# Ranks counted from both ends of a region, and ScalarE takes three groups of the finishing

## The diff under test

Of the four edges of a partition the first two now get rows counted up from the start of their block, and the last two get rows counted down from its end; so an edge looks at one neighbour and not at three, and two of the sets of matmuls shrink. The rows left free lie in the middle of a block and are cleared there. Seven units of the fifth region move from behind the loop into it (`AT_END` 42 to 35, `UNITS`), ScalarE scales and shifts groups 0, 2 and 4 of the finishing (`ON_SCALAR`), GpSimd scales groups 1 and 3, VectorE scales the others, and the guard against a zero divisor is one operation.

```diff
-FULL = (400, 432, 304, 208, 112, 32)
+FULL = (384, 384, 288, 160, 96, 0)
-         43: ((3, 6, 8, 16),), 44: ((3, 11, 0, 16),), 45: ((3, 11, 0, 16),), 46: ((3, 11, 0, 16),), 47: ((3, 10, 0, 14),),
-         48: ((4, 7, 4, 14),)}
-AT_END = 42
+         43: ((3, 6, 8, 16),), 44: ((3, 12, 0, 16),), 45: ((3, 12, 0, 16),), 46: ((3, 12, 0, 16),), 47: ((3, 7, 0, 9),),
+         48: ((4, 14, 0, 14),)}
+AT_END = 35
-    ON_VECTOR = (1, 3, 5, 6, 7, 8)
+    ON_VECTOR = (5, 6, 7, 8)
+    ON_SCALAR = (0, 2, 4)
+    ON_POOL = (1, 3)
...
                 if isinstance(s, int) and s == 2:
-                    pool.wait_ge(zeroed[0], 16)
+                    pool.wait_ge(zeroed[0], 32)
...
-                    if f > 0 and f - 1 not in ON_VECTOR:
+                    if f - 1 in ON_POOL:
                         stretch(f - 1)
+                    if f in ON_SCALAR:
+                        continue
                     pool.wait_ge(mean_ready, f + len(FINISH) * again + 1)
...
                     pe.matmul(psRank[:, 0:J * NBK], drop_own[:, :], o, start=False, stop=False, skip_group_check=True)
-                    pe.matmul(psRank[:, 0:J * NBK], count_rest[:, :], o, start=False, stop=False, skip_group_check=True)
-                    for j in range(1, J):
-                        m = pe.matmul(rank4[:, 0:j, :], ones_b[:, :], o[:, j:j + 1, :].to_broadcast([P, j, NBK]),
-                                      start=False, stop=False, skip_group_check=True)
+                    for j, rest_ in ((0, count_rest), (2, count_rest_down)):
+                        pe.matmul(rank4[:, j:j + 2, :], rest_[:, :], o[:, j:j + 2, :], start=False, stop=False, skip_group_check=True)
+                    for j, ones in ((0, ones_b), (2, minus_ones)):
+                        m = pe.matmul(rank4[:, j, :], ones[:, :], o[:, j + 1, :], start=False, stop=False, skip_group_check=True)
                     m.then_inc(counted, 1)
...
-                    m = pe.matmul(psRank[:, 0:J * NBK], count_own[:, :], o, start=False, stop=False, skip_group_check=True)
-                    for j in range(J - 1):
-                        m = pe.matmul(rank4[:, j + 1:J, :], ones_b[:, :], o[:, j:j + 1, :].to_broadcast([P, J - 1 - j, NBK]),
-                                      start=False, stop=False, skip_group_check=True)
+                    for j, own, ones in ((0, count_own, ones_b), (2, count_own_down, minus_ones)):
+                        pe.matmul(rank4[:, j:j + 2, :], own[:, :], o[:, j:j + 2, :], start=False, stop=False, skip_group_check=True)
+                        m = pe.matmul(rank4[:, j + 1, :], ones[:, :], o[:, j, :], start=False, stop=False, skip_group_check=True)
                     m.then_inc(rank_made, 1)
...
+            def shift(f, again=0):
+
+                b, n, _ = FINISH[f]
+                q = place(f)
+                act.wait_ge(bias_made, before(f, again, ON_SCALAR) + 1)
+                if f >= ZR or again:
+                    act.wait_ge(out_done[out_place(f)], 16 * outs_before(f, again))
+                for k in range(n):
+                    m = nc.scalar.activation(result(f)[:, k, :], y[q][:, k, :], ACT.Identity, scale=var[:, q, k, :], bias=bias[:, q, k, :])
+                m.then_inc(y_shifted, 1)
...
                 for f in range(len(FINISH)):
                     finish(f, again)
+                    if f - 1 in ON_SCALAR:
+                        shift(f - 1, again)
                     if f > 0:
                         send(f - 1, again)
...
+            nc.vector.scalar_tensor_tensor(out=count_own_down[:, :], in0=ident[:, :], scalar=BIG, in1=earlier[:, :], op0=ALU.mult, op1=ALU.subtract)
+            nc.vector.tensor_scalar(count_rest_down[:, :], count_rest[:, :], -1.0, None, ALU.mult)
+            nc.vector.memset(minus_ones[:, :], -1.0)
...
-                nc.vector.tensor_scalar(fix[:, q, 0:n, :], acc[:, b:b + n, D:D + 1], 0.0, None, ALU.is_le).then_inc(fixed, 1)
-                dve.wait_ge(fixed, m + 1)
-                nc.vector.tensor_tensor(fix[:, q, 0:n, :], acc[:, b:b + n, D:D + 1], fix[:, q, 0:n, :], ALU.add).then_inc(den_added, 1)
+                nc.vector.scalar_tensor_tensor(out=fix[:, q, 0:n, :], in0=acc[:, b:b + n, D:D + 1], scalar=0.0, in1=acc[:, b:b + n, D:D + 1],
+                                               op0=ALU.is_le, op1=ALU.add).then_inc(den_added, 1)
...
+                if f in ON_SCALAR:
+                    dve.wait_ge(rstd_ready, m + 1)
+                    nc.vector.tensor_tensor(bias[:, q, 0:n, :], mean[:, q, 0:n, :], var[:, q, 0:n, :], ALU.mult).then_inc(bias_made, 1)
```

More of the change, by code:

```diff
@@ L65, in node_sums_kernel @@
     GREST = NG - 1 - (GT - 1) * P
-    PART = tuple(NB * sum(CAP[:c]) * P for c in range(PARTS))
-    DUMP = NB * sum(CAP) * P
-    ROWS = DUMP + GE + NG * GE
+    GUARD = NG * GE // 2
+    PART = tuple(GUARD + NB * sum(CAP[:c]) * P for c in range(PARTS))
+    DUMP = GUARD + NB * sum(CAP) * P
+    ROWS = DUMP + GE + GUARD
     LAST_WINDOW = N - P
@@ L124, in node_sums_kernel @@
         count_rest = sb("count_rest", [P, P], BF16)
+        count_own_down = sb("count_own_down", [P, P], BF16)
+        count_rest_down = sb("count_rest_down", [P, P], BF16)
+        minus_ones = sb("minus_ones", [P, P], BF16)
         drop_own = sb("drop_own", [P, P], BF16)
@@ L136, in node_sums_kernel @@
         start_i = sb("start_i", [1, PARTS, NBK], I32)
-        start_f = sb("start_f", [1, PARTS, NBK])
+        start_f = sb("start_f", [1, PARTS, 2, NBK])
         zero = sb("zero", [ZP, max(FULL) * ROW // ZP])
@@ L155, in node_sums_kernel @@
         low_f = sb("low_f", [P, T])
-        counts = sb("counts", [1, PARTS, NB])
-        early = sb("early", [1, NB])
+        counts = sb("counts", [1, PARTS, 2, NB])
+        both = sb("both", [1, PARTS, NB])
+        early = sb("early", [1, 2, NB])
         limits = sb("limits", [1, 2 * PARTS + 2])
@@ L217, in node_sums_kernel @@
         mean = sb("mean", [P, YR + 2, 14, 1])
+        bias = sb("bias", [P, YR + 2, 14, 1])
         sq = sb("sq", [P, 14, D])
@@ L326, in node_sums_kernel @@
         sums_ready = sem("sums_ready")
-        fixed = sem("fixed")
         den_ready = sem("den_ready")
@@ L330, in node_sums_kernel @@
         z_scaled = sem("z_scaled")
+        y_shifted = sem("y_shifted")
+        bias_made = sem("bias_made")
         y_added = sem("y_added")
@@ L462, in outs_before, with before @@
             return sum(n for e, n in each if e < f) + again * sum(n for _, n in each)
-        def scaled_before(f, again, vector):
-            kind = [e for e in range(len(FINISH)) if (e in ON_VECTOR) == vector]
+        CENTRED = tuple(f for f in range(SHARED) if f not in ON_SCALAR)
+        def before(f, again, kind):
             return len([e for e in kind if e < f]) + again * len(kind)
@@ L475, in clear_first @@
             rest = (CAP[0] * P - FULL[0]) * ROW // ZP
-            region = rows_dram[0:PART[1], :].rearrange("(b r) f -> b (r f)", b=NB)
-            eng.dma_start(region[b:b + n, FULL[0] * ROW:].rearrange("b (p f) -> p b f", p=ZP),
+            side = FULL[0] // 2 * ROW
+            region = rows_dram[PART[0]:PART[1], :].rearrange("(b r) f -> b (r f)", b=NB)
+            eng.dma_start(region[b:b + n, side:CAP[0] * P * ROW - side].rearrange("b (p f) -> p b f", p=ZP),
                           zero[:, 0:rest].rearrange("p (a f) -> p a f", a=1).to_broadcast([ZP, n, rest])).then_inc(zeroed[0], 16)
         def clear_first_last(eng):
-            region = rows_dram[0:PART[1], :].rearrange("(b r) f -> b (r f)", b=NB)
-            eng.dma_start(region[NB - 1, 0:FULL[0] * ROW].rearrange("(p f) -> p f", p=ZP), zero[:, 0:FULL[0] * ROW // ZP]).then_inc(zeroed[0], 16)
+            side = FULL[0] // 2 * ROW
+            region = rows_dram[PART[0]:PART[1], :].rearrange("(b r) f -> b (r f)", b=NB)
+            for first in (0, CAP[0] * P * ROW - side):
+                eng.dma_start(region[NB - 1, first:first + side].rearrange("(p f) -> p f", p=ZP), zero[:, 0:side // ZP]).then_inc(zeroed[0], 16)
         block_ = ctx.enter_context(nc.Block())
@@ L565, in clear @@
                 rest = (C - FULL[c]) * ROW // ZP
-                sp.dma_start(region[:, FULL[c] * ROW:].rearrange("b (p f) -> p b f", p=ZP),
+                side = FULL[c] // 2 * ROW
+                sp.dma_start(region[:, side:C * ROW - side].rearrange("b (p f) -> p b f", p=ZP),
                              zero[:, 0:rest].rearrange("p (a f) -> p a f", a=1).to_broadcast([ZP, n, rest])).then_inc(zeroed[c], 16)
-                if isinstance(b, int) and b + n == NB:
-                    sp.dma_start(region[n - 1, 0:FULL[c] * ROW].rearrange("(p f) -> p f", p=ZP), zero[:, 0:FULL[c] * ROW // ZP]).then_inc(zeroed[c], 16)
+                if isinstance(b, int) and b + n == NB and side:
+                    for first in (0, C * ROW - side):
+                        sp.dma_start(region[n - 1, first:first + side].rearrange("(p f) -> p f", p=ZP), zero[:, 0:side // ZP]).then_inc(zeroed[c], 16)
```

(60 more changed lines are left out.)

## The computation

```python
def _L0_gnn_ref(hidden_atom_emb, edge_emb, W1, b1, W2, b2, linear_coef, edge_list):
    hidden_edge_emb = jnp.tanh(edge_emb @ W1 + b1) @ W2 + b2
    msg = hidden_atom_emb[edge_list[:, 1]] * hidden_edge_emb
    attn = jnp.exp(msg @ linear_coef)
    dest = edge_list[:, 0]
    n = hidden_atom_emb.shape[0]
    num = jax.ops.segment_sum(msg * attn, dest, num_segments=n)
    den = jax.ops.segment_sum(jnp.broadcast_to(attn, msg.shape), dest, num_segments=n)
    return jnp.where(den > 0, num / den, num)
edge_index_t = jnp.stack([src, dst], axis=1)
x = _layernorm(x + _L0_gnn_ref(x, edge_attr_64, W1, b1, W2, b2, coef, edge_index_t), axis=-1)
```

## Where the time went without the edit

| | us |
|---|---|
| median of 3 runs | 2111.57 |
| profiled execution, its own time | 2106.56 |
| its span | 2103.7 |
| PE (TensorE) busy | 1806.7 (86%) |
| DVE (VectorE) busy | 1446.7 (69%) |
| ACT (ScalarE) busy | 954.7 (45%) |
| POOL (GpSimd) busy | 1560.1 (74%) |

### One profiled run, no edit

How to read it: one execution, slowest core, us unless ns; L and a number is a source line. 1 busy time by engine, 2 the same in 40 slices (tenths; PEclk the granted TensorE clock), 3 DMA queues, 4 the chain that set the end, 5 groups by cost and what they waited for, 6 DMA issues and landing times.

```text
span 2103.7 us, 52048 instructions
## 1 busy us (share of the span) xinstructions
PE 1806.7 (86%) x15764; PEld 1451.3 (69%) x15764; DVE 1446.7 (69%) x3388; ACT 954.7 (45%) x3767; POOL 1560.1 (74%) x1601
## 2 busy tenths in 40 slices
PE   7877787777889998977789999897989999999794
PEld 5655555445678887855567788785778787888694
DVE  7755555555677777755567787775777687888677
ACT  5644444444444444444444444445444344444335
POOL 4777777777777777777777777777777777777745
PEclk9988878888998999988789999998899899999895
DMA  6633333345555556433355555643566644554462
GB/s 189 164 97 93 104 95 99 101 102 152 142 146 145 157 148 172 112 84 84 85 133 136 153 151 148 161 115 82 151 160 171 176 138 133 151 138 116 114 135 67
DMA packets 317819, 273.49 MB, mean 130 GB/s; under 512 B 134556, under 2 KB 266799, under 8 KB 317659
## 3 DMA queue, kind: packets, MB, share of 16 engines
q1 hardware_dynamic: 250963, 209.08, 39.1%
q0 software_dynamic: 50048, 52.95, 7.9%
q10 hardware_dynamic: 16648, 9.51, 1.7%
HBM read 186.66 MB, written 84.70 MB: 129 GB/s over the span
## 4 chain that ended last, share of the span: by engine, by line
POOL 49%; PE 20%; issue 18%; DMA 5%; DVE 4%; ACT 3%; SPq 1%; POOLq 0%; DVEq 0%; ACTq 0%
POOL scattered_rows L638 48%; PE bank L815 5%; DMA scattered_rows<-rows,slot 4%; PE bank L749 3%; PE bank L836 2%; PE bank L766 2%; PE bank L759 2%; ACT rows L920 1%; PE bank L732 1%; PE bank L716 1%; PE bank L740 1%; DMA win<-in_x 1%; PE bank L747 1%; PE bank L713 1%; ACT sq L989 1%
## 5 line engine op out<-in xcount | busy, mean ns | idle before, releaser
L638 POOL DMA_INDIRECT scattered_rows<-rows,slot x1564 | 1517.0, 970 | 495.2 <-issue 463.4
L1181 DVE TENSOR_REDUCE slot<-bank 128x4 uint32<-128x396 f32 x391 | 221.4, 566 | 456.2 <-DMA scattered_rows<-rows,slot 417.9
L815 PEld LDWEIGHTS bank<-back_all,index_f 128*128 128x128 f32 x3388 | 413.9, 196 | 16.4 <-issue 9.1
L815 PE MATMUL bank<-back_all,index_f 128*128 128x65 f32 x3388 | 410.5, 276 | 6.0 <-DVE acc L1230 6.0
L920 ACT ACTIVATE rows<-rows 128x64 f32<-128x64 f32 x1564 | 411.6, 337 | 0.1
L929 ACT COPY xg<-bank 128x256 f32<-128x256 f32 x391 | 145.9, 373 | 538.2 <-PE bank L759 504.1
L937 ACT COPY edT<-bank 128x256 f32<-128x256 f32 x391 | 143.6, 367 | 509.4 <-PE bank L740 504.0
L713 PE MATMUL bank<-hot,drop_own 128*128 128x396 bf16 x391 | 139.0, 355 | 209.0 <-DVE slot L1181 208.6
L749 PE MATMUL bank<-W2d,h 128*128 128x128 f32 x1564 | 308.5, 325 | 0.0
L766 PE MATMUL bank<-edT,W1d 128*128 128x256 f32 x782 | 281.7, 444 | 3.6 <-ACT edT L937 3.6
L749 PEld LDWEIGHTS bank<-W2d,h 128*128 128x128 f32 x1564 | 228.7, 211 | 53.6 <-issue 14.0
(11 more groups left out here) (128 smaller groups left out, 2694.1 us busy)
## 6 DMA issues: line engine op xcount, KB each, us to landing
ed<-in_edge_attr SPq DMA_DIRECT2D x390, 128.0 KB
rel_all<-relative_dst SPq DMA_DIRECT2D x194, 256.0 KB
back_all<-scattered_rows SPq DMA_DIRECT2D x98, 330.0 KB
scattered_rows<-rows,slot POOLq DMA_INDIRECT x1564
back_all<-scattered_rows SPq DMA_DIRECT2D x49, 264.0 KB, 3.5
win<-in_x SPq DMA_DIRECT2D x391, 32.0 KB
back_all<-scattered_rows SPq DMA_DIRECT2D x49, 198.0 KB, 4.1
scattered_rows<-zero ACTq DMA_DIRECT2D x14, 433.1 KB
```

Of the source, the lines that this page charges most:

```text
L638: nc.gpsimd.indirect_dma_start(out=rows_dram[:, :], out_offset=bass.IndirectOffsetOnAxis(ap=slot[:, v, j:j + 1], axis=0), in_=rows[:, v, j ...
L815: m = pe.matmul(psSums[un.half][:, b * ACC:(b + 1) * ACC], pick0[un.c][:, un.pick, b * CAP[un.c] + k, :], back0[un.c][:, un.v, b, k, 0:ACC ...
L1181: nc.vector.tensor_reduce(slot[:, u, :], psRank[:, 0:J * NBK].rearrange("p (j b) -> p j b", j=J), AX.X, ALU.max).then_inc(slot_ready, 1)
```

## Measured

About level: a run takes 0.21% more time than it did.

The change made the kernel 0.21% slower: the ratio to the kernel before is 1.0021, with a 95% interval of 1.0013 to 1.0029. The medians of the same comparison are 2112.26 us after (12 runs, 2107.15 to 2116.47) and 2107.12 us before (12 runs, 2104.88 to 2112.99). The span of the profiled execution went from 2103.7 to 2109.9 us, and the mean granted TensorE clock over it from 0.907 to 0.867.

The account below looks back on a forecast made before the run. GpSimd was taken to bound the kernel to the end of the edge loop, TensorE to set the pace behind it. From 2111.6 us, -7.0 for the moved pairs and +0.5 for loss gave 2105 us, range 2100 to 2110.

Parts of the forecast that it names:

- net zero: In the finishing: two shifts nearly hidden, each pair of groups about 0.5 us shorter, the third shift costing about 1.5 us.
- The third shift: In the finishing: the shift of the fifth group, ahead of the short last groups, costs about 1.5 us.
- The way that was named for a slower kernel: In the finishing: three shifts unhidden at 3.7 us each, +11 us, giving 2116 us; chance of slower 0.07.
- The moved units: Behind the loop: two of twelve pairs of sums, 3.49 us each, move into the loop, 7.0 us less.
- The loss in the loop: Last seven steps: 28 returning matmuls take 3.4 us against 7 times 0.6 us saved; 0.5 us of loss kept.
- the saved matmuls are off the path: In the loop: two thirds of 363 us of TensorE matmuls go, 0.6 us a step, without changing the time.

## Review

### Why the prediction was wrong

Forecast were 2105 us with a range of 2100 to 2110, and a chance of 0.79 of faster. That was a gain of 6.5 us, reckoned from 2111.57 us. The kernel got 0.21% slower (1.0021, interval 1.0013 to 1.0029), 2112.26 us for 2107.12.

**The main cause is the shifts on ScalarE, and the step that failed is their net zero.** A shift is the last scaling and shifting of the rows of one group, which ScalarE took over for three groups of the finishing. The forecast had two of them nearly hidden, with 0.5 us won in each of two pairs of groups by less work elsewhere, and 1.5 us paid for the third, and called the sum zero. With the three shifts alone put back on VectorE and GpSimd, the kernel took 2104.20 us, a ratio of 0.9978 (0.9968 to 0.9988): the shifts cost 0.43%, about 9 us, and without them the change would have been a gain of 0.22%. (With the moved units put back as well, the shifts cost 0.26%, 5.5 us, by 1.0038 against 1.0012; the finishing was longer by 8.2 us there too, in one execution of each.) The profile says how. From the first squares of the finishing to the end, the kernel took 58.9 us before, 65.5 changed, and 57.1 with the shifts put back: 8.4 us. Two terms were mis-sized:

- A shift was priced at 3.7 us, by the 0.26 us of the scaling of message rows in the loop. It measured 4.65 us: one operation takes 424 ns where the scaling and the squares take 337 and 332, and fourteen in a row come one each 0.33 us. The scaling row was the wrong neighbour: four scalings in a row take 1.05 us, about 0.24 us apart, but they have one operand for each partition where the shift has two. The Trainium skill, page "ScalarE: Activation LUTs", section "What ACT_TABLE_LOAD costs", gives about 93 ns for each such pointer operand and lets operations back to back overlap by as much. The trace agrees, with 424 less 332 ns for the second operand, and 0.33 us apart.
- The room was taken as one sum, from the period of two groups (16.24 us) less two runs of squares (4.76 us each), 6.7 us. ScalarE's free time stands in pieces, one in front of the squares of each group: 2.6 to 3.1 us from the third to the sixth group with the shifts put back, 3.27 and 2.80 us in front of the third and the fourth in the kernel before, each ended by the mean from VectorE. A shift of 4.7 us with the 0.4 us of issuing the store is 2 us too long for a gap of 3.1, so the next squares waited for ScalarE. From the second to the sixth group's squares the changed kernel took 33.98 us (2052.53 to 2086.51), and 31.66 (2051.38 to 2083.04) with the shifts put back: 1.2 us a pair in place of a gain of 0.5. The larger part stands behind that: from the squares of the sixth group to the end it is 23.4 us against 17.0.

The third shift, of the fifth group, was named as the costly one, at 1.5 us. With it alone given back to GpSimd the kernel took 2108.20 us, a ratio of 0.9998 (0.9988 to 1.0008), 5 us less than with all three. The intervals leave room for 2 to 8 us, so the times alone don't exclude an equal share of 2.8 us for each of the three; the finishing got 4.0 of its 8.4 us shorter. The third shift starts at 2091.64 us, and the squares of the seventh group wait for it until 2096.84; behind it three short groups follow each other on ScalarE. The forecast let only a part of 3.7 us through. In front of the squares of the last two groups ScalarE has 0.5 to 0.6 us free with the shifts put back, so there is next to nothing to hide in. The way that was named for a slower kernel, all three shifts unhidden on the path at 11 us, was thus closest to what came, at 8.4 us in the trace and 9 by the times.

**The moved units were right in size, with a slip in the count.** Seven units of the fifth region, two of twelve pairs of sums behind the loop, went into the loop. Forecast were 7.0 us won behind the loop and 0.5 lost in it. With the shifts out of the way, the kernel with the units moved had a ratio of 0.9978 and the one without 1.0012: 0.34%, 7.2 us. With the shifts in place the difference was 0.17% (1.0038 against 1.0021), with intervals that overlap, so that figure is the less certain one. The loss in the loop rested on 28 matmuls that come back there, 3.4 us of TensorE against 4.2 saved. The record has 56 more of them (3444 for 3388), at the same 0.12 us 6.8 us, more than was saved. That this cost little is luck as far as these runs go: with the shifts put back, the pairs began at 1995.97 us with the units moved and at 1995.87 without.

**That the saved matmuls are off the path, and so neither bring nor cost anything, was wrong in the second half.** The ranks counted from both ends take 792 columns a step from TensorE. GpSimd's scatters did stay (1518.1 us busy, 465.6 us of issue), and the saving brought nothing. But with units and shifts both put back, and the cheap ranks kept, the kernel was slower than before at 1.0012 (1.0002 to 1.0021). When four matmuls of 198 columns that nobody reads were added to each step, it became 0.9992 (0.9983 to 1.0001). So the saved work costs some 0.2%, 4 us, and the limits, clearing and guards that stay in both kernels come to no measurable loss. The granted clock is the likely reason: over the span it is 0.907 before, 0.859 with the cheap ranks and 0.898 with the idle matmuls, in the profiled executions, and the ranges over eleven runs each do not touch (0.859 to 0.874 and 0.898 to 0.917). At the two levels of 1.2 and 2.4 GHz, 0.54 is nearly all the lower one: that is what the kernel with the cheap ranks had from 1970 to 1980 us, after VectorE had waited 2.68 and 2.50 us for scatters and TensorE 1.42 and 1.48 us for VectorE behind them. Eight matmuls of a unit took 1.60 us there, and 0.84 with the idle matmuls at a clock of 1.00. The last steps hang on TensorE there. That the clock alone makes the 4 us is argued: the added work also changes what TensorE does between its waits, and no run separates the two. The Trainium skill, page "TensorE: Matmul & The Clock Gate", section "HAM oscillation — how this bites in real kernels", describes a kernel in which waits for data let the clock fall so that the next work starts slow. The trace agrees in that the slow stretch follows such waits.

Not expected either was the longer VectorE block between the loop and the summing, which works out the limits that tell whether the regions are wide enough: 4.7 us (1991.48 to 1996.20) for 2.9 (1986.10 to 1988.97). TensorE stands idle for 6.0 us there, before for 4.2. With the block shortened again the ratio was 1.0019 against 1.0021. Whether its 1.8 us reach the end stays open, since the timing is too coarse for it.

Taken back in this order, the parts are 2.5 us for ranks, limits and guards, -7.2 for the moved units and 9.1 for the shifts. They come to the 4.4 us of 1.0021 by the way they were taken, as differences along one row of kernels, so their sum is no check. In the other order it is 5.5 for the shifts and -3.6 for the units. Against the forecast of -6.5, the shifts' 9.1 us make most of the miss of 10.9. In the finishing the kernel with the shifts put back is 1.8 us faster than before (57.1 for 58.9), and of what stays changed there only the single guard operation touches it; no run took the guard alone, so that it is the guard is argued and not shown.

### What to carry to other kernels

Free time of an engine is worth what stands in front of each dependent operation, not its sum over a period: work given to an engine whose result the next stage waits for has to fit into each single gap, and a piece ahead of short groups, where there are hardly any gaps, is paid nearly whole. Price an operation by a row with the same operands. When matmuls are taken from a TensorE that waits in each step, look at the granted clock in the stretches where TensorE later sets the pace.

### What the runs showed of the hardware

- Added work made a kernel faster: 792 idle columns in nearly every step on TensorE took the ratio from 1.0012 (1.0002 to 1.0021) to 0.9992 (0.9983 to 1.0001) and the clock of the span from 0.859 to 0.898.
- An activation over 128x64 numbers in f32 took 424 ns with scale and bias both given for each partition, and 337 or 332 ns with one of them.
- A VectorE operation on a single partition of 588 numbers took 0.75 us, more than one on 128 partitions of 396 numbers each (0.56 us); four of them make up most of the 4.7 us of the limits.
